# A two-layer attention and expert kernel: second layer held until batch twelve, expert tiles split into half units

## The chip, the cores and the metric

The kernel runs on one core of one Trainium2 chip. The time is device microseconds (us) of one execution; three runs of the kernel before gave 1881.14 us as median (1880.64 to 1886.14). TensorE (PE) multiplies matrices, VectorE (DVE), ScalarE (ACT) and GpSimd (POOL) do the rest, SyncE (SP) issues most DMAs; each engine works through its own instructions in order, and semaphores tie them together.

## The reference, cut to what matters

16 batches of 112 rows of 256 numbers pass through two layers. Each layer is a cross attention with 16 heads over 375 keys, then a block of experts.

```
x = x + tanh(g) * L0_xattn(layernorm(x), ctx)      # softmax over all 375 keys
x = x + tanh(g) * L0_ffn(layernorm(x))             # 8 experts, each row goes to its best 2
x = x + tanh(g) * L1_xattn(layernorm(x), ctx)      # softmax over the 32 best keys of each row
x = x + tanh(g) * L1_ffn(layernorm(x))             # 16 small experts, best 4, computed densely

L0_ffn:  h = relu(x @ W1[e] + b1[e]);  y = h @ W2[e] + b2[e];  sum over the row's two experts, weighted
```

All numbers are float32. W1[e] is 256x1024 and W2[e] 1024x256, 1 MB each.

## The kernel before, in words

**Slots.** An attention batch is 14 slots of 128 query rows (one slot, one score tile of 128x375), worked in pairs. A slot is written here as (batch, slot), so (9, 0) is the first slot of batch 9. In an even slot TensorE makes the scores of both slots of the pair (line 635); VectorE takes their maxima (line 1104 in the first layer, lines 1107 and 1108 in the second), GpSimd negates them, ScalarE takes exponentials out of the score banks (lines 820 and 823), GpSimd scales, TensorE transposes (line 644) and ScalarE copies back. The second layer also needs the 32 best keys of each row: `select` on VectorE, eight instructions of some 0.5 us for each row tile of a slot, rounds 0 and 1 in the even slot and 2 and 3 in the odd one. The other stages of a batch (projections, norms, output, experts of the second layer) hang on fixed slots through the table `PLAN`.

**Experts of the first layer.** The batches are done in three groups (6, 6 and 4). When a group's attention is through, VectorE works out the rows' places (BASE0, BASE), GpSimd scatters the rows by expert into memory (PUT, in three parts), SP loads the first rows and weights (ROWS), and the rows are worked as tiles of 128: 18, 18 and 14 tiles, numbered 0 to 49. A tile is a transpose of its rows (R), a first product in two halves (U0, U1, line 779, out to `hT` through ScalarE), and a second product (D, line 786). Then GpSimd gathers the rows back (GET, three parts) and VectorE adds them to x (ADD). The second layer can take a batch once its group is added (`done`).

**The order.** All engines run the same list of steps, which `program` makes before anything runs: a step holds at most one slot of each layer, one unit of expert work and one event (BASE, PUT, GET ...). In a step an engine does the scores and maxima first, then the slots' other work, then the expert unit, then the event. `expert_units` says what a unit is: D of tile i-2, both halves of tile i-1, R of tile i. `program` keeps a count of TensorE's and VectorE's work in a pair of steps (tables `TENSOR` and `VECTOR`, in tenths of a us) and puts a unit (`UNIT`) or a first-layer slot beside the second layer only where TensorE's count is below VectorE's plus `BIAS`. Where the second layer isn't due (its next group not added), the first layer and the units go on without it. `free` keeps the first layer from running further than slot 8 of the second batch of the next group, until the group is dispatched.

**Buffers.** `w1`, `w2` and the rows (`xrow`) are held twice, by the tile's parity; `xT` and `hT` once. PSUM has two banks `mb` for everything but scores and transposes; they are taken in turn in program order, so a stage waits for the evacuation of the stage two before it. The score banks `sc` are one pair for each layer; while the first layer is alone it uses both in turn (`WIDE`).

**Queues.** SP's loads of weights stand in its order at the stage that frees the buffer: rows at R, first weights at U1, second weights at D, where SP then waits for the finished rows and stores them. The gathers write into the odd weight buffers.

## Time and profile before

| what | us |
|---|---|
| median of three runs | 1881.14 |
| the profiled execution's own time | 1889.67 |
| its span in the trace | 1887.8 |
| PE busy | 1456.8 (77%) |
| DVE busy | 1201.2 (64%) |
| ACT busy | 883.1 (47%) |
| POOL busy | 899.3 (48%) |

Busy times are of one execution; a matmul is pipelined, so TensorE's busy time is no measure of its peak. The granted clock of TensorE was 0.848 of full speed over the span. The shares are an average over stages: first layer alone, first layer beside expert tiles, both layers, second layer beside tiles, second layer alone. A window of the trace that starts and ends at a maximum of VectorE holds a whole number of pairs of slots, so the time of a slot in each stage can be read from it.

### The profile page before, as it was taken

Reading aid. Unit: us, or ns where it says so; the run is one execution under the profiler, and the core shown is the slowest. Engines: PE = TensorE matmul, PEld = TensorE weight load, DVE = VectorE, ACT = ScalarE, POOL = GpSimd, SP = SyncE. Lnnn points to the kernel's source line nnn. Section 1 sums busy time; section 2 is a strip of 40 time slices with the busy share of each in tenths; the row PEclk is TensorE's granted clock in tenths of the full one; section 3 lists DMA queues with packets and bytes.
Section 4 is the critical chain, followed back from the end, with each engine's and each line's share of the span. In section 5 each row is a group of like instructions: output and inputs, shape, how many; then the busy total and the mean of one; then the engine's idle time right before and its main releaser. Section 6 shows DMA issues by size and latency. Waiting matters only on the chain.

```text
span 1887.8 us, 30704 instructions
## 1 busy us (share of the span) xinstructions
PE 1456.8 (77%) x9750; PEld 1059.2 (56%) x9750; DVE 1201.2 (64%) x3809; ACT 883.1 (47%) x2662; POOL 899.3 (48%) x1320
## 2 busy tenths in 40 slices
PE   5888859996777887779989667769888566757665
PEld 3655548885454555468768545448676344434443
DVE  2333411012698988854472099984778799999994
ACT  4767624543665555445554344434444244334431
POOL 4657552123575656553343455453344544444443
PEclk9989869997887978789989877779998777787787
DMA  5000048872000000336636200047632100000000
GB/s 204 15 12 18 10 166 266 272 264 64 9 12 15 12 9 11 114 99 236 216 100 207 92 1 12 3 156 230 206 122 77 33 3 9 11 11 3 9 3 5
DMA packets 56931, 156.60 MB, mean 83 GB/s; under 512 B 14946, under 2 KB 36052, under 8 KB 43604
## 3 DMA queue, kind: packets, MB, share of 16 engines
q1 hardware_dynamic: 53700, 147.30, 23.6%
q0 software_dynamic: 3072, 7.34, 1.2%
q8 instruction: 80, 1.31, 0.3%
q14 instruction: 79, 0.65, 0.1%
HBM read 140.20 MB, written 14.42 MB: 82 GB/s over the span
## 4 chain that ended last, share of the span: by engine, by line
DVE 35%; PE 34%; POOL 12%; issue 9%; ACT 4%; POOLq 3%; DVEq 3%; DMA 1%; ACTq 0%
DVE rest L1126 15%; PE mb L779 10%; DVE tops L1134 9%; PE mb L786 9%; POOL etile L971 4%; PE sc L635 4%; PE tb L644 2%; PE mb L740 2%; POOL rden L978 2%; DVE tops L1107 2%; PE mb L688 2%; DVE tops L1108 2%; ACT hT L913 2%; PE mb L658 1%; POOLq L979 1%
## 5 line engine op out<-in xcount | busy, mean ns | idle before, releaser
L971 POOL TENSOR_TENSOR etile<-etile,rden 128x375 f32<-128x375 f32 x448 | 354.7, 813 | 44.3 <-issue 14.7
L1126 DVE MATCH_REPLACE8 rest<-tops,rest 128x375 f32<-128x375 f32 x672 | 354.7, 533 | 0.2 <-issue 0.2
L988 POOL TENSOR_TENSOR etile<-etile,rest 128x375 f32<-128x375 f32 x224 | 215.1, 981 | 277.0 <-DVE rest L1126 273.0
L644 PE MATMUL tb<-ident,etile 128*125 128x128 f32 x1344 | 270.5, 329 | 95.6 <-POOL etile L971 93.3
L644 PEld LDWEIGHTS tb<-ident,etile 128*125 128x125 f32 x1344 | 212.0, 220 | 225.0 <-issue 207.2
L1134 DVE MAX8 tops<-rest 128x8 f32<-128x375 f32 x672 | 332.9, 537 | 0.0
L1104 DVE TENSOR_REDUCE top<-sc 128x2 f32<-128x750 f32 x112 | 104.7, 935 | 348.6 <-PE sc L635 348.2
L843 ACT ACTIVATE pT<-tb 125x384 f32<-125x384 f32 x448 | 212.9, 499 | 139.3 <-PE tb L644 138.2
L823 ACT ACTIVATE etile<-sc,negm 128x375 f32<-128x375 f32 x224 | 129.3, 577 | 193.4 <-POOL negm L966 193.3
L786 PE MATMUL mb<-w,hT 128*128 128x256 f32 x800 | 186.8, 388 | 9.2 <-ACT qt L892 2.8
L779 PEld LDWEIGHTS mb<-xT,w 128*128 128x128 f32 x1600 | 186.3, 192 | 4.7 <-DVE out_row L1233 0.8
L779 PE MATMUL mb<-xT,w 128*128 128x128 f32 x1600 | 187.0, 276 | 1.3 <-ACT kT L863 0.5
L635 PE MATMUL sc<-kT,qs 32*128 32x375 f32 x512 | 142.4, 637 | 46.5 <-ACT etile L823 37.8
L820 ACT ACTIVATE etile<-sc,negm 128x375 f32<-128x375 f32 x224 | 127.6, 585 | 92.1 <-POOL negm L966 91.9
L786 PEld LDWEIGHTS mb<-w,hT 128*128 128x128 f32 x800 | 151.7, 194 | 32.7 <-ACT qt L892 3.3
L913 ACT ACTIVATE hT<-mb,b 128x128 f32<-128x128 f32 x400 | 114.0, 368 | 103.7 <-PE mb L779 103.7
L966 POOL TENSOR_SCALAR negm<-top 128x2 f32<-128x2 f32 x112 | 25.3, 226 | 277.9 <-DVE top L1104 276.9
L635 PE MATMUL sc<-kT,qt 64*128 64x375 f32 (+1 forms) x384 | 123.6, 587 | 34.4 <-ACT etile L823 25.6
L688 PE MATMUL mb<-ctxT,wk 128*128 128x375 f32 x256 | 122.5, 613 | 20.1 <-DVE X L1178 16.9
L1107 DVE MAX8 tops<-sc 128x8 f32<-128x375 f32 x112 | 61.0, 545 | 106.4 <-PE sc L635 105.5
L694 PE MATMUL mb<-wv,ctxT 128*125 128x256 f32 x384 | 101.9, 404 | 29.0 <-DVE X L1178 24.1
L1006 POOL TENSOR_TENSOR yrow<-yrow,b 128x256 f32<-128x256 f32 x50 | 36.4, 728 | 182.4 <-ACT yrow L919 182.3
(167 smaller groups left out, 2219.4 us busy)
## 6 DMA issues: line engine op xcount, KB each, us to landing
w<-in_w SPq DMA_DIRECT2D x100, 1024.0 KB, 5.0
ctxT<-in_ctxT SPq DMA_DIRECT2D x32, 375.0 KB, 3.0
b<-in_b SPq DMA_DIRECT2D x50, 128.0 KB, 4.3
xrow<-tile_rows SPq DMA_DIRECT2D x50, 128.0 KB, 4.4
tile_out<-yrow SPq DMA_DIRECT2D x50, 128.0 KB, 5.0
tile_rows<-w SPq DMA_DIRECT2D x3, 768.0 KB, 12.9
out_x<-out_row SPq DMA_DIRECT2D x16, 112.0 KB, 1.9
X<-in_x SPq DMA_DIRECT2D x1, 1680.0 KB, 10.3
```

The costliest lines, as they stand in the source:

```text
L635: pe.matmul(sc[banks_of(layer, serial(step, layer))[0]][:, i, 0:KEYS], who, kT[layer][rows, c, :], start=True, stop=True)\
L644: mm = pe.transpose(tb[k][0:KCH, t * P:(t + 1) * P], etile[layer][g % RING][:, t * KCH:(t + 1) * KCH], ident[:])
L688: mm = pe.matmul(m[:, 0:KEYS], w[layer, "k"][:, c, oc * P:(oc + 1) * P], ctxT[layer][:, c, :], start=(c == 0), stop=(c == DC - 1))
L779: mm = pe.matmul(m[:, i * TILE:(i + 1) * TILE], w1[arg % 2][:, c, at:at + P], xT[:, c, :], start=(c == 0), stop=(c == DC - 1))
L786: mm = pe.matmul(m[:, 0:D], hT[:, i, :], w2[arg % 2][:, i, :], start=(i == 0), stop=(i == FT - 1))
L823: act.activation(e[:], src[:, s % 2, 0:KEYS], ACT.Exp, bias=bias_s, scale=SCALE)\
L843: act.activation(dst, src, ACT.Copy).then_inc(t_copied[k], 1)
L913: a = act.activation(hT[:, j, :], m[:, i * TILE:(i + 1) * TILE], ACT.Relu, bias=b1t[arg % 2][:, j:j + 1])
L971: pool.tensor_tensor(e[:], e[:], rden[layer][:, s:s + 1].broadcast_to([P, KEYS]), ALU.mult)\
L988: pool.tensor_tensor(e[:], e[:], rest[(g + i) % RESTS][:], ALU.subtract)
L1126: ins = dve.match_replace(z[:], top[:, 8 * r:8 * r + 8], z[:] if r else e[:], 0.0)
L1134: linked(dve.max(tops[:, s + i, 8 * r + 8:8 * r + 16], rest[(g + i) % RESTS][:]))
```

## The change

`HOLD` keeps the second layer's preparation back until the first layer's next slot is past (12, 0). `expert_units` now yields half units: U0 of a tile with D of the tile before, then R of the next tile with U1 of this one; so D stands between the two halves of the next tile's first product, and the transposed rows `xT` and the hidden rows `hT` are held twice. Where the second layer isn't due, a step takes two half units (`DENSE`). The planner counts 37 for a half unit and decides for a pair of steps at once; a surplus on either engine is carried over. The first weights are loaded in two halves, each as soon as that half is evacuated. One empty step stands ahead of BASE and six behind ROWS (`REST_B`, `REST_R`). PUT, GET and ADD are parted by batch, ADD in three events, and the second layer may go on after the first. The norms' output `xn` is held for each use.

```diff
-UNIT = 76
-BIAS, EXTRA = 30, 9999
+REST_B, REST_R, REST_A = 1, 6, 0
+UNIT, DENSE = 37, 2
+BIAS, BIAS0, FORGET = 30, 30, 300
+HOLD = 12, 0
...
 def expert_units(g):
     tiles = range(START[g], START[g + 1])
-    for i in range(len(tiles) + 2):
-        unit = []
-        if i >= 2:
-            unit.append(("D", tiles[i - 2]))
-        if 1 <= i <= len(tiles):
-            unit += [("U0", tiles[i - 1]), ("U1", tiles[i - 1])]
-        if i < len(tiles):
-            unit.append(("R", tiles[i]))
-        yield unit
+    yield [("R", tiles[0])]
+    for i, t in enumerate(tiles):
+        yield [("U0", t)] + [("D", s) for s in tiles[:i][-1:]]
+        yield [("R", s) for s in tiles[i + 1:i + 2]] + [("U1", t)]
+    yield [("D", tiles[-1])]
...
+def part_of(g, part):
+    first = [FIRST[g] + SIZES[g] * i // PUTS for i in range(PUTS + 1)]
+    return range(first[part], first[part + 1])
...
-            self.waiting = [("GET", (self.g, i)) for i in range(PUTS)] + [("ADD", self.g)]
+            self.waiting = [("GET", (self.g, i)) for i in range(PUTS)] + [None] * REST_A \
+                + [("ADD", (self.g, i)) for i in range(PUTS)]
...
+        if event and event[0] == "ADD" and event[1][1] == 0:
+            self.done = self.g
...
         due = bool(one) and due_now(back, *one[min(count, len(one)) - 1])
+        if due and one[0][0] < 0 and back.slots and back.slots[0] <= HOLD:
+            due = False
...
+            for first in mine:
+                zero = back.slot()
+                unit = [stage for _ in range(DENSE) for stage in back.unit()]
+                yield Step(None, zero, unit, back.events())
+            continue
...
+        while more < min(len(mine), len(back.units)) and tensor < vector + BIAS:
+            more, tensor = more + 1, tensor + UNIT
+        beside = count == 1 or tensor < vector + BIAS0
...
+        tensor, vector = max(tensor, vector - FORGET), max(vector, tensor - FORGET)
...
-        xT = sb("xT", [P, DC, TILE])
-        hT = sb("hT", [P, FT, TILE])
+        xT = [sb(f"xT{k}", [P, DC, TILE]) for k in both]
+        hT = [sb(f"hT{k}", [P, FT, TILE]) for k in both]
...
-            def load_up(t):
+            def load_up(t, half):
...
-                    if stage == "U1" and more:
+                    if stage in ("U0", "U1") and more:
                         wait_turn(sp, (None, stage), m_evacuated, turns)
-                        load_up(arg + 2)
+                        load_up(arg + 2, int(stage[1]))
...
-                    dve.wait_ge(mix_landed, due(mix_landed, 16 * SIZES[arg] * TOP))
+                    g, part = arg
+                    mine = part_of(g, part)
+                    dve.wait_ge(mix_landed[part], due(mix_landed[part], 16 * len(mine) * TOP))
```

TensorE in the first group's tiles, beside the first layer alone. Before (`w2` is D, `w1` the halves of the first product, `xrow` R, the last digit the buffer by the tile's parity):

```order
L786 MATMUL mb1<-w2_0,hT 128x256 x8
L779 MATMUL mb0<-xT,w1_1 128x128 x8
L779 MATMUL mb1<-xT,w1_1 128x128 x8
L769 MATMUL mb0<-ident,xrow0 128x128 x2
L635 MATMUL sc1<-kT0,qs0 128x375 x2
L644 MATMUL tb1<-ident,etile0_5 125x128 x3
L786 MATMUL mb1<-w2_1,hT 128x256 x8
L779 MATMUL mb0<-xT,w1_0 128x128 x8
L779 MATMUL mb1<-xT,w1_0 128x128 x8
L769 MATMUL mb0<-ident,xrow1 128x128 x2
```

And now:

```order
L780 MATMUL mb1<-ident,xrow0 128x128 x2
L791 MATMUL mb0<-xT1,w1_1 128x128 x8
L791 MATMUL mb1<-xT0,w1_0 128x128 x8
L798 MATMUL mb0<-w2_1,hT1 128x256 x8
L653 MATMUL tb0<-ident,etile0_2 125x128 x3
L697 MATMUL mb1<-ctxT0,wk0 128x375 x2
L780 MATMUL mb0<-ident,xrow1 128x128 x2
L791 MATMUL mb1<-xT0,w1_0 128x128 x8
L791 MATMUL mb0<-xT1,w1_1 128x128 x8
L798 MATMUL mb1<-w2_0,hT0 128x256 x8
```

A step still holds one tile's work, but the second product now follows the other tile's first half, and the transposes come first.

TensorE in the second group's last tiles. Before, at tiles 31 to 33, only the first layer stands between the tiles (`etile0`, `ctxT0`):

```order
L786 MATMUL mb0<-w2_0,hT 128x256 x8
L779 MATMUL mb1<-xT,w1_1 128x128 x8
L779 MATMUL mb0<-xT,w1_1 128x128 x8
L769 MATMUL mb1<-ident,xrow0 128x128 x2
L644 MATMUL tb1<-ident,etile0_4 125x128 x3
L688 MATMUL mb0<-ctxT0,wk0 128x375 x2
L786 MATMUL mb1<-w2_1,hT 128x256 x8
L779 MATMUL mb0<-xT,w1_0 128x128 x8
L779 MATMUL mb1<-xT,w1_0 128x128 x8
L769 MATMUL mb0<-ident,xrow1 128x128 x2
```

And now, at the second group's middle tiles, the second layer's slots stand between the halves (`sc1<-kT1,qs1` are its scores, `wq1` and `hid` its stages):

```order
L791 MATMUL mb1<-xT0,w1_0 128x128 x8
L798 MATMUL mb0<-w2_1,hT1 128x256 x8
L653 MATMUL tb1<-ident,etile1_0 125x128 x3
L780 MATMUL mb1<-ident,xrow1 128x128 x2
L791 MATMUL mb0<-xT0,w1_0 128x128 x8
L644 MATMUL sc1<-kT1,qs1 128x375 x2
L653 MATMUL tb0<-ident,etile1_1 125x128 x3
L719 MATMUL mb1<-xqT1,wq1 128x112 x2
L765 MATMUL mb0<-ident,hid 128x112 x4
L791 MATMUL mb1<-xT1,w1_1 128x128 x8
L798 MATMUL mb0<-w2_0,hT0 128x256 x8
```

The tile's work is spread over two steps, and the second layer goes on beside it. By the list of steps, the second layer starts after first-layer slot (12, 0) where it started after (8, 13); it then has 16 slots beside the first layer, 4 alone, 12 beside the first layer and tiles, 46 beside tiles 24 to 35, two steps without it (first-layer slots (14, 6) and (14, 7), the second group's return), 34 beside the first layer, 12 alone, 23 beside tiles 36 to 47, 15 beside the last ones, two empty steps, and goes on from (11, 8) alone. Before, it stood still after slot (5, 7) for ten first-layer slots.

VectorE at the first group's return. Before (`X<-w1_1` and `X<-w2_1` are the add, `top0` the first layer's maxima, `stats1Q` the second layer's first norm):

```order
L1210 COPY count<-mb1 1x8
L1246 SCALAR_TENSOR_TENSOR X<-w1_1,w_of,X 112x256 x4
L1246 SCALAR_TENSOR_TENSOR X<-w2_1,w_of,X 112x256 x2
L1246 SCALAR_TENSOR_TENSOR X<-w1_1,w_of,X 112x256 x4
L1246 SCALAR_TENSOR_TENSOR X<-w2_1,w_of,X 112x256 x2
L1066 TENSOR_TENSOR bqm1<-bq1,own 128x12
L1104 TENSOR_REDUCE top0<-sc1 128x2
L1137 BN_STATS stats1Q<-X 112x6
```

And now:

```order
L1222 COPY count<-mb1 1x8
L1115 TENSOR_REDUCE top0<-sc1 128x2
L1259 SCALAR_TENSOR_TENSOR X<-w1_1,w_of,X 112x256 x4
L1115 TENSOR_REDUCE top0<-sc0 128x2
L1259 SCALAR_TENSOR_TENSOR X<-w1_1,w_of,X 112x256 x4
L1259 SCALAR_TENSOR_TENSOR X<-w2_1,w_of,X 112x256 x4
L1115 TENSOR_REDUCE top0<-sc1 128x2
L1148 BN_STATS stats0Q<-X 112x6
```

The add is in three parts, first-layer maxima stand between them, and the second layer's first norm no longer follows.

## Rows read from the trace of the kernel before

**Rows 1.** The page's slices: VectorE's busy tenths in 40 equal parts.
```profile
DVE  2333411012698988854472099984778799999994
```

**Rows 2.** Windows: us; PE, PEld, DVE, ACT, POOL busy (instructions); clock; DMA share; GB/s.
```profile
48.30:199.70 151.40, 131.65 (x1071) 89.08 (x1071) 56.83 (x145) 106.04 (x332) 98.19 (x165) 0.92 0.05 14
265.60:441.30 175.70, 167.33 (x1167) 148.06 (x1168) 16.67 (x43) 79.88 (x265) 41.19 (x67) 0.99 0.71 234
441.30:470.70 29.40, 16.80 (x106) 9.93 (x104) 7.02 (x23) 8.87 (x28) 14.71 (x17) 0.69 0.18 52
...
809.70:924.30 114.60, 106.22 (x777) 89.89 (x776) 53.63 (x162) 57.60 (x188) 49.45 (x74) 0.96 0.56 187
993.20:1092.50 99.30, 76.88 (x491) 63.43 (x489) 23.28 (x64) 39.27 (x127) 37.12 (x51) 0.87 0.43 138
...
1268.50:1330.60 62.10, 57.52 (x415) 50.63 (x416) 26.70 (x90) 29.53 (x96) 17.98 (x23) 1.00 0.72 236
1342.50:1467.90 125.40, 108.46 (x699) 83.65 (x698) 106.02 (x349) 62.13 (x185) 53.42 (x74) 0.92 0.32 105
...
1534.70:1788.10 253.40, 169.96 (x952) 107.88 (x952) 244.68 (x805) 100.80 (x277) 120.11 (x165) 0.76 0.03 9
...
484.20:1887.80 1403.60, 1062.45 (x6922) 762.99 (x6912) 1083.27 (x3498) 627.63 (x1855) 675.05 (x947) 0.83 0.21 68
```

**Rows 3.** Windows, line 1104 alone (first layer's maxima, one for two slots): VectorE busy (count).
```profile
48.30:199.70 151.40, 32.85 (x35) 0.92 0.05 14
```

**Rows 4.** Windows, line 1107 alone (second layer's maxima, one for two slots).
```profile
484.20:563.70 79.50, 4.32 (x8) 0.83 0.04 11
...
809.70:924.30 114.60, 2.78 (x5) 0.96 0.56 187
...
1092.50:1149.80 57.30, 2.74 (x5) 0.83 0.01 3
1149.80:1219.10 69.30, 3.79 (x7) 0.75 0.03 8
1219.10:1254.30 35.20, 1.62 (x3) 0.65 0.47 162
1268.50:1330.60 62.10, 1.67 (x3) 1.00 0.72 236
1342.50:1467.90 125.40, 6.57 (x12) 0.92 0.32 105
1467.90:1506.80 38.90, 1.65 (x3) 0.79 0.14 40
1534.70:1788.10 253.40, 15.14 (x28) 0.76 0.03 9
1569.60:1887.80 318.20, 16.75 (x31) 0.76 0.02 7
```

**Rows 5.** Windows, line 779 alone (first product, 32 a tile): PE busy, PEld busy.
```profile
809.70:924.30 114.60, 33.71 (x288) 33.50 (x288) 0.96 0.56 187
1268.50:1330.60 62.10, 22.41 (x192) 22.38 (x192) 1.00 0.72 236
```

**Rows 6.** Windows, line 786 alone (second product, 16 a tile): PE busy, PEld busy.
```profile
809.70:924.30 114.60, 29.45 (x128) 23.80 (x128) 0.96 0.56 187
1268.50:1330.60 62.10, 22.08 (x96) 17.86 (x96) 1.00 0.72 236
```

**Rows 7.** Timeline around tiles 47 to 49: start, us, engine, line, out<-in, [idle before <-releaser].
```profile
1434.70 0.38 PE L769 MATMUL mb<-ident,xrow 128*128 128x128 f32 x2
...
1437.48 0.90 PE L635 MATMUL sc<-kT,qs 32*128 32x375 f32 x4 [0.98 <-ACT etile L823]
...
1438.45 0.56 DVE L1107 MAX8 tops<-sc 128x8 f32<-128x375 f32 x1 [2.97 <-PE sc L635]
```

**Rows 8.** Timeline, the first two of twelve gathers of the first group's return.
```profile
445.32 1.07 POOL L1039 DMA_INDIRECT w<-tile_out,row_of  x1 [2.83 <-issue]
446.70 0.94 POOL L1039 DMA_INDIRECT w<-tile_out,row_of  x1 [0.30 <-issue]
```

More of the change, by code:

```diff
@@ L207, in events @@
             else:
-                self.done, self.g, self.stage = self.g, self.g + 1, "attend"
-        return [event]
+                self.g, self.stage = self.g + 1, "attend"
+        return [event] if event else []
     def unit(self):
@@ L306, in __init__ @@
     def __init__(self):
-        self.n, self.at = 0, {}
+        self.n, self.at, self.up, self.rows = 0, {}, {}, {}
     def __call__(self, *name):
@@ L368, in build @@
         vz = [sb(f"vz{l}", [KCH, KC, PAIRS, 3 * DK]) for l in both]
-        xn = [sb(f"xn{l}", [SEQ, D]) for l in both]
+        xn = {(l, k): sb(f"xn{l}{k}", [SEQ, D]) for l in both for k in "QF"}
         xqT = [sb(f"xqT{l}", [P, DC, SEQ]) for l in both]
@@ L461, in build @@
         rstd_ready = sem("rstd_ready")
-        xn_ready = sem("xn_ready")
+        xn_ready = {(l, k): sem(f"xn_ready{l}{k}") for l in both for k in "QF"}
         ldiff_ready = sem("ldiff_ready")
@@ L477, in build @@
         x_scattered = sem("x_scattered")
-        w1_landed = [sem(f"w1_landed{k}") for k in both]
+        w1_landed = [[sem(f"w1_landed{k}_{half}") for half in both] for k in both]
         w2_landed = [sem(f"w2_landed{k}") for k in both]
@@ L481, in build @@
         y_stored = [sem(f"y_stored{k}") for k in both]
-        mix_landed = sem("mix_landed")
+        mix_landed = [sem(f"mix_landed{i}") for i in range(PUTS)]
         mix_added = sem("mix_added")
@@ L766, in run @@
                 if stage == "R":
+                    turns.rows[arg] = turns.at[None, stage]
                     pe.wait_ge(xrow_landed[arg % 2], due(xrow_landed[arg % 2], 16))
```

116 lines of the change are left out of this document (54 added, 62 removed).

## The prediction

> **What bounds the kernel now.** I read the busy digits by slice first, then windows laid from one VectorE maximum to another, then the waits inside them. The digits show two regimes: VectorE at 0 to 4 tenths in the first ten slices, at 8 or 9 from the twelfth on, with holes in slices 18 to 23 and 28 [rows 1]. A window from the second layer's first maximum (484.2) to the end puts a number on the holes: 1403.6 us with VectorE busy 1083.3, so 320 us idle [rows 2].
>
> What a slot costs in each regime (two slots to each counted maximum):
> - First layer alone: 151.4 us for 35 pairs, 2.163 a slot, TensorE busy 87% [rows 2, 3].
> - Second layer alone: 253.4 us for 28 pairs, 4.525 a slot, VectorE busy 97%: VectorE bounds it [rows 2, 4].
> - Both layers without tiles: 57.3 us for 5 pairs, 5.73 a slot; while the first layer only finishes, 69.3 for 7, 4.95 [rows 4].
> - Second layer with a tile in every slot: 62.1 us for 6, TensorE busy 93% at granted clock 1.00, VectorE 43%: TensorE bounds it [rows 2, 4].
> - Second layer with six tiles in 24 slots: 125.4 against 108.6 without, so 2.8 a tile [rows 2, 4].
> - Both layers with a tile in every slot: 114.6 for 10 [rows 2, 4].
>
> A tile on TensorE: 22.41 / 6 = 3.74 for the first product, 22.08 / 6 = 3.68 for the second, 0.38 for the transposes, 7.8 in all [rows 5 to 7]. With that, a second-layer slot takes (62.1 − 46.8) / 6 = 2.55 of TensorE, waits included, and a slot of both layers (114.6 − 9 × 3.74 − 8 × 3.68 − 10 × 0.38) / 10 = 4.77 [rows 2, 5 to 7].
>
> The largest hole is the window 993.2 to 1092.5: 99.3 us with VectorE busy 23.3 [rows 2]. The second layer stands still there after slot (5, 7), since batch 6 needs the second group's experts, whose tiles 30 to 35 are still being worked off beside the first layer.
>
> **The hold.** The second layer's preparation moves from first-layer slot (9, 0) to (12, 1). Up to the first group's end little moves: dispatch is one slot later (2.2), three more first-layer slots stand ahead of tile 0 (6.5, of which two then lie ahead at the end too), and the dense stretch gets back some of the 8.4 us that TensorE idles in it [rows 2]. I take its end 4 us later, with the first layer at slot (8, 12) instead of (8, 10). The return: before, 29.4 us for four slots worth 8.7 [rows 2], so 20.7 lost: VectorE's add waits for all 12 gathers, which GpSimd issues about 1.25 us apart [rows 8], 15 us. Now the three adds follow in three slots and the first layer moves between; GpSimd's 15 us and the 2.8 it waits for the store stay [rows 8], less what the first layer leaves it free over six slots, 13.0 − 3 × 98.19 / 35 = 4.6 [rows 2, 3]: 13.2 lost. Slot (9, 0) is then at 441.3 + 4 + 4.3 + 13.2 = 463, 8 earlier than the 470.7 before. Three batches at 42 × 2.163 = 90.9, one slot, 2.2, and the 13.5 us that preparation took (470.7 to 484.2): the second layer's first maximum at 569 instead of 484. The hold costs 85.
>
> **Second layer from there, by slots** (112 to batch 8, 50 to slot (11, 8)):
> 1. 16 slots of both layers, as the first 8 pairs before, 79.5 [rows 4], and the dispatch's extra, 35.2 − 6 × 4.525 = 8.1 [rows 4]: 87.6.
> 2. 4 slots alone: 18.1.
> 3. 12 slots of both layers with 6 transposes, 11 half first products, 5 second products; TensorE bounds: 12 × 4.77 + 2.3 + 20.6 + 18.4 = 98.5.
> 4. 46 slots alone with 12 transposes, 25 halves, 13 second products. VectorE's floor is 208.2, TensorE's sum 46 × 2.55 + 46.8 + 47.8 + 4.6 = 216.5; at 2.8 a tile it is 243.9. The cause of the 2.8: the whole tile stands in one slot, and ScalarE's exponentials for the pair queue behind its evacuations; the next scores then wait for ScalarE 0.98 and VectorE for the scores 2.97 [rows 7]. Now 5.5 us of it stand in one slot and 2.2 in the next, so I take 1.8 a tile, nearest to that row: 231.2.
> 5. The return at (5, 7): between the 11.7 that the last return lost (38.9 for 6 slots [rows 4]) and 20.7 [rows 2]: 17. Only two first-layer slots stand alone here now; the 99.3 us hole is gone.
> 6. 34 slots of both layers: 20 × 5.73 + 69.3 = 183.9.
> 7. 12 slots alone with a dispatch: 54.3 + 8.1 = 62.4. The six added empty steps let the scatter land under them.
> 8. 23 slots with 11 tiles, one every two slots; TensorE bounds: 58.7 + 4.6 + 41.1 + 36.8 = 141.2 (VectorE's floor 104.1).
> 9. 15 slots with the last 3.5 tiles: 67.9 + 6.3 = 74.2.
> 10. The last return: near the 11.7 before, with the same 8 gathers and two slots over them instead of three: 13.
> 11. From (11, 8) to the end, unchanged: 318.2 [rows 4].
>
> Sum 1245.3, on 569: a span of 1814 against 1887.8. So 1403.6 becomes 1245, 158 less, for 85 paid. The profiled execution's own time was 1889.67, 1.9 over its span; the median of the runs, 1881.14, is 6.7 under the span. I predict 1814 − 6.7 = 1807.
>
> **Edits at nothing.** The first layer scores in both pairs of banks while alone, now for 87 pairs instead of 66; that is the pace of 2.163 and stays. GpSimd's scatters and gathers are grouped by batch, as many as before. The norm's output held per use takes waits off VectorE; where it bounds, it idles 8.7 us in 56 slots [rows 2], so the gain lies between 0 and 0.16 a slot; I take 0. The first weights in two halves: same bytes, the DMA engines busy 0.71 of the dense stretch [rows 2], 6.9 us a tile of 9.8; each half is asked for nearly two tiles ahead, which hides it. If the halves took half as long again for their half of the bytes, 6.9 would become 8.6, still under a tile; at twice, 10.3, and some 10 us more in 18 tiles. I take 0 and keep 10 as the other end.
>
> Behind the second product SP waits for GpSimd's bias add; the next loads of weights and rows queue behind that, as before; a tile every two slots leaves 12 us for it.
>
> **A rule on regimes.** The windows show a first-layer slot costing 5.73 − 4.525 = 1.2 beside the second layer and 2.163 alone [rows 2 to 4], so each of the 43 slots that the hold takes from beside it loses 0.96: 41 in all, which the sum above holds already. The Trainium skill (Perfetto Trace Analysis, Optimization Strategy) says that a kernel whose bounding engine changes over time may gain by interleaving those regimes. By that rule the hold is a loss, 1881 + 41 = 1922 if it stood alone, and the tiles carried on beside the second layer are the gain.
>
> **Rivals.**
> - Slower: a half tile delays a pair as much as a whole one. Each tile of steps 4, 8 and 9 then costs 62.1 / 6 − 4.525 = 5.8 over its slots, the price of the dense row: 282, 168 and 88, so 92 more, 1899. It decides from 74 us more, 2.7 a tile on all 27. Against it: whole tiles spaced four slots cost 2.8 already. 6%.
> - Slower: the hold isn't repaid. Its 41 us are lost and the 99.3 us hole stays: 1881 + 41 = 1922. For it, the price of a slot; against it, the hole stays only if tiles 30 to 35 still run without the second layer, and in the order of the program they stand between its slots. This is the outcome by the Trainium skill's rule on regimes (Perfetto Trace Analysis, Optimization Strategy). 2%.
> - More: tiles hide wholly under VectorE. Step 4 at 216.5, step 9 at 67.9, step 8 without TensorE's idle of 0.77 a slot (62.1 − 57.5 over 6 [rows 2]) at 123.5: 39 less, 1768. For it: the split is 5.5 and 2.2, under a pair's 9. 17%.
> - Next to nothing: some of the first rival, some of this; 4%.
>
> **How the numbers follow.** The forecast, between 1785 and 1845, has 61%; the stretch from there to 1875, where returns cost 20.7 and the tiles 2.8 to 4, 10%. Each run here can be told from no change at about 0.3%, 5.6 us. Faster: 61 + 10 + 17 = 88%; within 0.3%: 4%; slower: 8%. All terms at their low ends (first layer −8, step 3 −10, returns −7, the third rival's 39) give 1743; at their high ends (first layer +8, step 3 +10, step 4 at 2.8 a tile +13, step 6 at +5, step 8 at the dense row's price +26, step 9 +4, returns +4) 1877. 8 in 10 lie within 1762 to 1862.
>
> **What would show it.** First maximum of the second layer near 569; no stretch of 50 us with VectorE under half busy from there on; a span from that maximum to slot (11, 8) of about 927 against 1085; tile slots of step 4 near 5.0 us; TensorE at granted clock 0.9 or over in steps 3 and 8. Wrong would be: pairs with a tile still at 12 us or more, a wait of TensorE for weights, or the returns over 25 us each.

## The result and the profile after

The changed kernel takes 1902.65 us (median of 4 runs, 1897.73 to 1907.62), against 1881.9 for the kernel before in the same rounds: a ratio of 1.0106, with a 95% interval of 1.0074 to 1.0139. It is 1.1% slower. The forecast was 1807 us, 5% below the measured time, and a faster kernel.

The profiled execution took 1907.62 us, its span 1905.9. The page of the changed kernel has for VectorE, in tenths of 40 slices:

```profile
DVE  2333410002435874478878588999865788999994
```

Against [rows 1], the deep hole of slices 18 to 23 is gone, as forecast, but from slice 13 to slice 25 no nine stands. The hole has been spread, not filled.

Windows of the changed kernel, laid as in the forecast from one VectorE maximum to another (us; busy us of PE, PEld, DVE, ACT, POOL with instructions; granted clock; DMA share; GB/s). Two bounds are no maxima: 1063.9 is where VectorE's work on slot (5, 7) ends, and 1503.4 is halfway through the pair of (10, 6). In order: steps 1, 3, 4, 5, 6, 8 and 11 of the forecast.

```profile
579.80:683.40 103.60, 72.42 (x394) 46.52 (x395) 77.76 (x247) 48.70 (x147) 61.44 (x88) 0.74 0.22 71
...
701.10:825.70 124.60, 105.25 (x633) 80.09 (x634) 62.03 (x200) 55.34 (x172) 47.85 (x71) 0.87 0.30 97
825.70:1063.90 238.20, 203.63 (x1412) 162.14 (x1413) 201.50 (x657) 112.55 (x341) 102.78 (x142) 0.95 0.40 128
1063.90:1088.30 24.40, 10.62 (x53) 7.91 (x51) 5.09 (x10) 5.72 (x19) 15.31 (x19) 0.71 0.25 75
1088.30:1290.30 202.00, 139.19 (x978) 95.95 (x979) 179.93 (x578) 93.76 (x273) 108.88 (x155) 0.77 0.03 8
...
1348.80:1503.40 154.60, 135.20 (x900) 111.30 (x896) 101.85 (x334) 70.57 (x218) 57.74 (x78) 0.94 0.54 171
...
1584.60:1905.90 321.30, 203.38 (x1163) 128.44 (x1163) 283.77 (x939) 114.81 (x312) 143.65 (x192) 0.76 0.03 8
```

Beside the forecast, with a kernel that differs by one number (E1 below: the second layer starts one slot later):

| stretch of the second layer | forecast | changed | E1 |
|---|---|---|---|
| first maximum, (0, 0) | 569 | 579.8 | 579.4 |
| step 1, both layers | 87.6 (16 slots) | 103.6 (16) | 96.5 (16, the last without the first layer) |
| step 2, alone | 18.1 | 17.7 (4) | 13.0 (3) |
| step 3, both and tiles | 98.5 (12) | 124.6 (12) | 115.8 (13) |
| steps 4 and 5, to (5, 8) | 248.2 | 262.6 | 257.6 |
| step 6, (5, 8) to (8, 0) | 183.9 | 202.0 | 190.4 |
| steps 7 to 10, to (11, 8) | 290.8 | 294.3 | 280.1 |
| step 11, to the end | 318.2 | 321.3 | 325.1 |
| from (0, 0) to the end | 1245.3 | 1326.1 | 1278.5 |

The second layer starts 95.6 us later than before (579.8 for 484.2) and gets back 77.5 (1326.1 for 1403.6 [rows 2]). The forecast had 85 and 158. What is missing stands in steps 1, 3, 4 to 5 and 6, 75 us in all, and in the first maximum, 11.

In steps 3 and 6 VectorE's even slots wait for scores, 46.3 and 10.0 us in all. In the order of the program one thing differs there from the kernel before: the hold lets the second layer begin at first-layer slot (12, 1), so that **the slots of the two layers meet differently**. In both steps both layers' even slots stand in the same step, where in the kernel before an even slot of one stood with an odd one of the other; and in step 6 slots of the same number meet, (6, 0) with (15, 0), so that the stages which hang on a slot fall together for both layers. The timeline of the changed kernel shows step 6's longest wait, ahead of slot (6, 2) (start, us, engine, line, out<-in, [idle before <-releaser]; L697 makes keys, L644 scores):

```profile
1139.72 1.55 PE L697 MATMUL mb<-ctxT,wk 128*128 128x375 f32 x4
...
1143.33 2.87 PE L697 MATMUL mb<-ctxT,wk 128*128 128x375 f32 x4 [2.05 <-ACT hidT L915]
...
1146.13 1.14 PE L644 MATMUL sc<-kT,qs 32*128 32x375 f32 x8
...
1147.37 0.56 DVE L1118 MAX8 tops<-sc 128x8 f32<-128x375 f32 x1 [5.46 <-PE sc L644]
```

The keys of both layers stand in a row ahead of the scores of both, and VectorE waits 5.46 us. In E1, at the same slot of the second layer, TensorE goes by fours:

```profile
1106.00 1.62 PE L644 MATMUL sc<-kT,qs 32*128 32x375 f32 x4
...
1109.73 2.73 PE L697 MATMUL mb<-ctxT,wk 128*128 128x375 f32 x4
1112.39 0.90 PE L644 MATMUL sc<-kT,qs 32*128 32x375 f32 x4
```

The pair of (6, 0) takes 14.6 us in the change and 11.8 in E1. A shared step isn't dear as such: the pair of (6, 4), beside (15, 4), takes 10.1 us in the change and 10.0 in E1.

### The profile page after: what moved, and what is told of

The parts are those of the page before. It is cut to its first block, busy times and chain, and to the rows that moved or that the text cites. A ratio compares the mean times of both kernels' runs of the same rounds, so it can differ in the third digit from the quotient of the medians.

```text
span 1905.9 us, 31334 instructions
## 1 busy us (share of the span) xinstructions
PE 1463.0 (77%) x9750; PEld 1065.3 (56%) x9750; DVE 1207.1 (63%) x3809; ACT 880.4 (46%) x2662; POOL 900.8 (47%) x1320
## 4 chain that ended last, share of the span: by engine, by line
DVE 33%; PE 30%; POOL 13%; issue 10%; ACT 7%; POOLq 3%; DVEq 2%; DMA 1%; ACTq 0%
DVE rest L1137 15%; PE mb L791 9%; DVE tops L1145 9%; PE mb L798 9%; POOL etile L982 5%; PE sc L644 5%; POOL rden L989 2%; DVE tops L1118 2%; DVE tops L1119 2%; PE tb L653 2%; POOLq L990 2%; POOL w L1050 1%; ACT etile L835 1%; PE mb L667 1%; ACT qt L904 1%
## 5 line engine op out<-in xcount | busy, mean ns | idle before, releaser
L855 ACT ACTIVATE pT<-tb 125x384 f32<-125x384 f32 x448 | 216.9, 499 | 198.9 <-PE tb L653 196.8
L791 PE MATMUL mb<-xT,w 128*128 128x128 f32 x1600 | 216.7, 295 | 38.7 <-ACT xnT L894 11.0
L791 PEld LDWEIGHTS mb<-xT,w 128*128 128x128 f32 x1600 | 204.8, 208 | 49.9 <-ACT xnT L894 13.1
L798 PE MATMUL mb<-w,hT 128*128 128x256 f32 x800 | 188.4, 390 | 11.8 <-DVE out_row L1245 4.8
L644 PE MATMUL sc<-kT,qs 32*128 32x375 f32 x512 | 132.9, 606 | 43.9 <-ACT etile L832 18.8
L644 PE MATMUL sc<-kT,qt 64*128 64x375 f32 (+1 forms) x384 | 132.1, 595 | 30.6 <-ACT etile L835 26.9
L697 PE MATMUL mb<-ctxT,wk 128*128 128x375 f32 x256 | 121.7, 610 | 9.3 <-DVE lrow L1195 5.1
L1137 DVE MATCH_REPLACE8 rest<-tops,etile 128x375 f32<-128x375 f32 x224 | 117.5, 532 | 0.0
L667 PE MATMUL mb<-pT,vz 125*32 125x112 f32 x3072 | 94.1, 276 | 23.3 <-ACT pT L855 23.3
```

The source lines that it names most:

```text
L644: pe.matmul(sc[banks_of(layer, serial(step, layer))[0]][:, i, 0:KEYS], who, kT[layer][rows, c, :], start=True, stop=True)\
L697: mm = pe.matmul(m[:, 0:KEYS], w[layer, "k"][:, c, oc * P:(oc + 1) * P], ctxT[layer][:, c, :], start=(c == 0), stop=(c == DC - 1))
L791: mm = pe.matmul(m[:, i * TILE:(i + 1) * TILE], w1[arg % 2][:, c, at:at + P], xT[arg % 2][:, c, :], start=(c == 0), stop=(c == DC - 1))
L798: mm = pe.matmul(m[:, 0:D], hT[arg % 2][:, i, :], w2[arg % 2][:, i, :], start=(i == 0), stop=(i == FT - 1))
L855: act.activation(dst, src, ACT.Copy).then_inc(t_copied[k], 1)
L1137: ins = dve.match_replace(z[:], top[:, 8 * r:8 * r + 8], z[:] if r else e[:], 0.0)
```

## The experiments

Times are medians; the ratio is to the kernel before, timed in the same rounds, with its 95% interval. A stretch is named by slots of the second layer and runs from the start of one maximum to that of another.

| | kernel | us | ratio |
|---|---|---|---|
| | the change | 1902.65 | 1.0106 (1.0074 to 1.0139) |
| E1 | change, start one slot later | 1861.01 | 0.9865 (0.9843 to 0.9887) |
| E2 | before, start one slot later | 1913.67 | 1.0144 (1.0109 to 1.0180) |
| E3 | change without the hold | 1897.83 | 1.0053 (1.0032 to 1.0073) |
| E4 | before with the hold | 1897.88 | 1.0066 (1.0040 to 1.0091) |
| E5 | change, one slot earlier | 1878.84 | 0.9972 (0.9958 to 0.9987) |
| E6 | change, two slots earlier | 1902.25 | 1.0097 (1.0063 to 1.0131) |
| E7 | E1 with whole tiles | 1874.26 | 0.9942 (0.9911 to 0.9974) |
| E8 | E1 without twelve scatters | 1850.07 | 0.9837 (0.9807 to 0.9868) |
| E9 | change, seven rests | 1897.42 | 1.0071 (1.0048 to 1.0094) |
| E10 | E1, groups 0 and 1 whole | 1865.46 | 0.9907 (0.9888 to 0.9926) |
| E11 | E1, group 0 whole | 1849.84 | 0.9819 (0.9799 to 0.9840) |
| E12 | change, start in batch 13 | 1879.27 | 0.9998 (0.9975 to 1.0021) |
| E13 | change, halves by rule | 1907.21 | 1.0101 (1.0077 to 1.0126) |
| E14 | E11, halves by rule | 1864.17 | 0.9883 (0.9864 to 0.9902) |
| E15 | E11, the rule turned round | 1873.14 | 0.9930 (0.9908 to 0.9953) |
| E16 | E11, scatters in six steps | 1860.96 | 0.9878 (0.9855 to 0.9900) |
| E17 | E11, so for group 1 alone | 1849.47 | 0.9822 (0.9802 to 0.9842) |

**E1, one slot later.**

```diff
-HOLD = 12, 0
+HOLD = 12, 1
```

> The changed kernel with its second layer held one slot longer (to slot 2 of batch 12 instead of slot 1) and nothing else. Theory P (parity): the hold of the change puts both layers' even slots into the same step, so that two scores, two maxima and two exponentials bunch up; stretches with both layers cost 60 us more than predicted because of it. One slot more swaps the parity, so 1845 to 1865 us, and TensorE's score waits on ScalarE's exponentials and VectorE's waits on scores in these stretches fall by more than half. Theory T (half tiles cost what whole tiles cost): no difference, 1897 to 1910 us. Theory H (the hold itself is not repaid): 2 to 5 us slower, 1905 to 1912 us.

1861.01 us: by the ratios 2.4% below the change, for one slot, and within theory P's range. Windows of E1: step 3, step 6, steps 7 to 10.

```profile
689.00:804.70 115.70, 97.80 (x668) 77.55 (x668) 68.14 (x215) 57.66 (x181) 52.53 (x76) 0.93 0.38 120
1062.30:1252.70 190.40, 144.58 (x961) 94.78 (x961) 177.15 (x576) 95.00 (x272) 103.60 (x148) 0.74 0.03 10
1252.70:1532.80 280.10, 233.98 (x1540) 181.74 (x1540) 221.73 (x727) 125.15 (x377) 129.08 (x173) 0.90 0.43 137
```

VectorE is busy nearly as long in step 6 (177.15 us for 179.93, beside 33 first-layer slots for 34) and idles 13.3 us for 22.1. What it waits for there (engine, line, releaser: us in all, times, longest), first in the change, then in E1:

```profile
DVE tops L1118 <- PE sc L644: 18.8, 5, 8.8
```

```profile
DVE top L1115 <- PE sc L644: 3.2, 2, 1.9
DVE tops L1118 <- PE sc L644: 2.3, 2, 1.3
```

Of the 18.8 us, 8.8 stand ahead of the window's first maximum, in the return. Inside the step 10.0 us are left for the 5.5 of E1, so these waits hold 4.5 of the 8.8 us. In step 3 the waits for scores hardly fall, from 46.3 us to 41.4. So theory P had the time, but its sign, these waits down by more than half, didn't come. From (0, 0) to (1, 0), with 14 slots of both layers in either, E1 takes 87.7 us for 90.2. And steps 7 to 10, where the second layer runs alone, gain 14.2, which the first layer can't explain. Both were taken up below.

**E2, the kernel before with its start one slot later**, so that its even slots coincide.

```diff
+        if due and one[0][0] < 0 and back.slots and back.slots[0] <= (9, 0):
+            due = False
```

> The kernel before with its second layer held back by one slot only (first layer at slot 1 of batch 9 when it starts, instead of slot 0), which puts both layers' even slots into the same step in the two stretches where both layers run; nothing else is changed. Theory P: 97 slots with both layers, 48 pairs, at 1.0 to 2.0 us more a pair: 1930 to 1980 us. Theories T and H: one slot's delay, 1880 to 1892 us.

1913.67 us, 1.4% slower: 27 us for one slot's delay, outside both ranges, with P's sign. The places speak against P as a price for each shared step. In the two whole batches from (1, 8) to (3, 8) each of the 14 pairs shares its step, and they take 166.6 us, for 167.8 in the kernel before. Most of the loss stands elsewhere: 7.2 us from (0, 0) to (1, 8), 4.3 at the dispatch and the tiles from (3, 8) to (5, 6), and 6.3 from (8, 0) to (11, 8), where the second layer is alone.

**E3 and E4, the change without its hold, and the hold alone.** E3: `HOLD = 9, 0`. E4: the two lines of E2 with `(12, 1)`, in the kernel before. In both the even slots stand apart.

> The changed kernel with the hold moved from batch 12 to the start of batch 9, where the second layer starts as early as the kernel before starts it, and with both layers' even slots in different steps; tiles are still in halves with buffers held twice. Theory P: the early start by itself moves little, 1850 to 1885 us. Theory T: the tiles cost what they did before, 1875 to 1895 us. Theory H: the whole loss was the hold, so this is the best of the kernels that start with tiles in halves, below 1860 us and at least 20 us below the kernel with the hold one slot longer.

> The kernel before (whole tiles, one set of buffers) with its second layer held to slot 2 of batch 12, in the order in which the layers' even slots stand in different steps. It is the hold alone. Theory P: the hold alone costs or gains little, 1865 to 1900 us. Theory H: the hold's delay of some 85 us at the second layer's start is repaid only in part, 1905 to 1930 us. Theory T says nothing of the hold, and expects this kernel at the changed kernel's time, 1895 to 1910 us.

Each alone makes the kernel slower: 1.0053 and 1.0066. In E3 the second layer reaches (5, 6) in 467.5 us from its first maximum, for 509.0 before; but then it stands still for 136.8 us, for 99.3 [rows 2], because the tiles that it waits for are no further. In E4 the first maximum is 96 us late and 89 of them are won back. Together, with the start one slot later (E1), they win 1.35%. Not all of it is the halves: E7 below has the hold and whole tiles like E4, and stands at 0.9942 for E4's 1.0066. So what else the change holds (the planner, the empty steps, the parted add, `xn` held per use) is worth 1.2% beside a hold, and the halves 0.8%. E4 and E7 also differ in which slots meet, and no run here parts the rest of the change.

**E5 and E6, the two slots on the other side.** `HOLD = 11, 13` (even slots apart) and `HOLD = 11, 12` (together).

> The changed kernel with its second layer starting beside slot 0 of batch 12 (one slot earlier than in the change), which like the kernel one slot later puts the layers' even slots into different steps. Theory P (parity): within 10 us of the 1861 of the kernel one slot later, so 1852 to 1870 us. Rival S (the one slot later happened to suit the place of the dispatch or of the tiles, and parity has no part): no reason for a gain, 1890 to 1910 us.

> The changed kernel with its second layer starting beside slot 13 of batch 11, two slots earlier than in the change, so that the layers' even slots share a step again. Theory P: as slow as the change, 1893 to 1912 us, although its two neighbours on either side with the other parity are near 1861. Rival S: a time between or beside its neighbours, 1855 to 1885 us.

Four neighbouring starts thus give 1902, 1879, 1903, 1861: together, apart, together, apart. The alternation is P's; the size isn't the same, 23 and 45 us by the ratios. From (5, 8) to (8, 0) the four agree with it to a tenth: 202.1, 190.5, 202.0, 190.4. So do steps 7 to 10: 294.2, 279.8, 294.3, 280.1. E5 loses its 18 us against E1 between (0, 0) and (5, 8): the stretch from (1, 4) to (5, 8) takes 395.0 us, for 396.7 in the change and 378.2 in E1.

These four hold only two meetings in step 6: (14, 8) with (5, 8) in the change and E6, (14, 9) in E1 and E5. And E6 parts sharing a step from which slots meet in step 3. It has the change's first-layer slots (13, 8) to (14, 5) and the change's tile units, step for step, with the even slots together as there; only the second layer is two slots further, (1, 8) to (2, 5) instead of (1, 6) to (2, 3):

```profile
701.10:810.40 109.30, 88.79 (x656) 72.57 (x657) 62.50 (x198) 53.35 (x166) 48.64 (x71) 0.88 0.35 109
```

These 12 slots take 109.3 us, for 124.6 in the change.

**E7, whole tiles.** E1 with the units of the kernel before.

```diff
-UNIT, DENSE = 37, 2
+UNIT, DENSE = 76, 1
...
 def expert_units(g):
...
+            unit += [("U0", tiles[i - 1]), ("U1", tiles[i - 1])]
```

> The kernel held one slot longer (1861 us) with its tiles worked whole again: both halves of the first product of a tile and the second product of the one before stand in one step, one such unit a step in the dense stretch, each charged 76 instead of 37 in the plan; the buffers stay held twice. Theory half (a half tile delays a pair less than half of a whole one): 20 to 40 us slower, 1880 to 1902 us, most of it between slots (1, 4) and (5, 6) and between (8, 0) and (11, 8) of the second layer. Theory T (a half costs what a whole one costs, the gain of this kernel over the one before is the parity and the dispatch): 1855 to 1867 us.

1874.26 us, 13 more than E1: less than the theory of halves had, more than none. It is a balance of larger terms: with whole tiles the first maximum comes 6.5 us earlier, (1, 4) to (5, 8) is 25.1 faster, with ten first-layer slots fewer done beside it, and steps 7 to 10 are 42 slower.

**E8, the dispatch.** E1 without the second group's twelve indirect scatters.

```diff
-                    for b in part_of(g, part):
+                    for b in part_of(g, part) if g != 1 else ():
...
```

The second group's tiles then work on the first group's rows, so the output differs; two waits on the scatters' count are set to match.

> The kernel held one slot longer (1861 us) without the 12 indirect scatters of the second group's rows (that group's tiles then work on the first group's rows, so its output differs from the reference). Theory G: the second layer's first batch costs some 14 us more than forecast because GpSimd's 12 scatters of 0.97 us each, and 0.27 us ahead of each, stand in its queue ahead of the negated maxima that the exponentials wait for. Without them the stretch from (0, 0) to (1, 0) falls from 88 to 73 to 78 us and the kernel to 1845 to 1852 us. Rival: the scatters are hidden, the stretch is slow for the first layer's gate and ranking: 1857 to 1864 us, stretch at 85 to 90 us.

1850.07 us, 11 less than E1, and (0, 0) to (1, 0) falls from 87.7 to 73.7: theory G, at its price. GpSimd's timeline in E1 shows the mechanism:

```profile
640.39 1.07 POOL L1040 DMA_INDIRECT tile_rows<-kept,row_of  x1 [0.17 <-issue]
641.77 0.95 POOL L1040 DMA_INDIRECT tile_rows<-kept,row_of  x1 [0.30 <-issue]
643.02 0.94 POOL L1040 DMA_INDIRECT tile_rows<-kept,row_of  x1 [0.30 <-issue]
644.27 0.94 POOL L1040 DMA_INDIRECT tile_rows<-kept,row_of  x1 [0.31 <-issue]
645.28 0.24 POOL L977 TENSOR_SCALAR negm<-tops 128x2 f32<-128x2 f32 x1
645.69 0.97 POOL L1040 DMA_INDIRECT tile_rows<-kept,row_of  x1 [0.17 <-issue]
```

Four issues, some 1.25 us apart, stand ahead of a negated maximum (L977), without which no exponential starts. In the stretch's windows, first of E1, then of E8, the price is seen on TensorE too:

```profile
579.40:667.00 87.60, 63.38 (x350) 40.06 (x350) 66.23 (x216) 40.11 (x120) 51.11 (x75) 0.68 0.24 77
```

```profile
581.50:655.10 73.60, 52.88 (x356) 34.57 (x356) 66.02 (x216) 41.18 (x125) 41.28 (x65) 0.79 0.24 76
```

GpSimd is busy 9.8 us less; TensorE 10.5 us less, for as many matmuls, at a granted clock of 0.79 for 0.68 (of 2.4 GHz; the lower level is 1.2).

**E9, seven empty steps behind a dispatch** instead of six, in the change: the even slots part after the dispatch, the start stays.

```diff
-REST_B, REST_R, REST_A = 1, 6, 0
+REST_B, REST_R, REST_A = 1, 7, 0
```

> The changed kernel with seven empty steps after a dispatch instead of six. The second layer is then one slot further when the second group's tiles begin, so the even slots still share a step in the first stretch of both layers, but no longer in the two later ones (beside the tiles, and from slot (5, 8) on); the last group's tiles begin at slot (8, 12), an even one, as in the change, and not at an odd one as in the kernel held one slot longer. Theory P (sharing a step costs, place by place): slots (5, 8) to (7, 0) fall from 128.7 to about 117 us, the stretch beside tiles from 10.4 to about 8.9 us a slot, and slots (9, 6) to (10, 4), where the second layer is alone with tiles, stay at 90.5, since there it is the slot at which the tiles begin that matters; 1870 to 1888 us. Rival F (the first stretch decides, or only the sum of both): all three stay as in the change, 1895 to 1912 us; or all three fall, 1855 to 1868 us.

All three stretches came out as P had them: 116.9 from (5, 8) to (7, 0) (for 128.7), 8.8 us a slot beside tiles (for 10.4), 90.1 from (9, 6) to (10, 4). The whole didn't: 1897.42. Windows of E9: steps 3, 4 (44 slots here, 46 in the change), 6, and 7 to 10.

```profile
702.40:816.60 114.20, 98.80 (x708) 77.07 (x707) 66.98 (x213) 58.46 (x182) 52.45 (x76) 0.91 0.39 122
816.60:1066.80 250.20, 210.10 (x1365) 167.02 (x1364) 194.50 (x634) 113.75 (x345) 100.26 (x138) 0.92 0.37 117
1085.70:1276.30 190.60, 141.19 (x961) 92.83 (x961) 177.08 (x576) 94.27 (x272) 103.02 (x148) 0.77 0.03 10
1276.30:1573.80 297.50, 242.15 (x1545) 188.09 (x1545) 225.60 (x730) 125.34 (x378) 131.15 (x175) 0.88 0.41 129
```

What step 3 wins, step 4 gives back: it takes longer for two slots fewer. So where the first layer stands sets the price of step 6 (some 11.5 us) and part of step 3's, and something else sets that of steps 4 and 7 to 10.

**E10 and E11, whole tiles by group.** `WHOLE = (0, 1)` and `WHOLE = (0,)` in E1: these groups' tiles are units as in E7, one in a step of the dense stretch, the others halves.

> The kernel held one slot longer (1861 us) with the tiles of the first two groups worked whole and those of the last group in halves. Whole tiles brought the second layer to slot (8, 10) 28 us earlier, with the last group's dispatch nine slots later; halves got through the last group's stretch, (8, 10) to (11, 8), 41 us faster. If the two add up except for the later dispatch: 1838 to 1856 us. Rival: the last group's halves, begun 10 slots later, don't fit under the slots that are left, and slot (11, 8) waits as long as with whole tiles: 1865 to 1876 us.

> The kernel held one slot longer (1861 us) with only the first group's tiles, those of the dense stretch, worked whole. With whole tiles all through, slot (8, 12) of the first layer came 13.5 us earlier and the second layer's first maximum 6.6 us earlier. So 1847 to 1858 us if halves in the dense stretch cost TensorE its idle time there; 1858 to 1864 us if the return takes it back.

E10, at 1865.46 us, is its rival: the last group's halves begin ten slots later and slot (11, 8) comes 41.2 us after (11, 6). What VectorE waits for there, from the waits of E10 between 1500 and 1541 us:

```profile
DVE X L1271 <- DMA w<-tile_out,row_of: 29.5, 2, 28.1
```

E11 is the fastest of all, 1849.84 us, 1.8% below the kernel before. Its dense stretch, from (7, 6) to (8, 12) of the first layer, takes 168.3 us, for 182.5 in E1, but whole units leave a tile for behind it: from the first transpose to the last second product it is 174.4 for 183.2. The first maximum comes 12.7 us earlier, of which 1.8 stand already at first-layer slot (7, 0).

**E12, the start in batch 13.** `HOLD = 13, 1`.

> The changed kernel with its second layer starting beside slot 2 of batch 13, 14 slots later than the kernel held one slot longer (1861 us), even slots in different steps. The dispatch of the second group then stands beside 6 slots of both layers instead of 20. Theory G (the dispatch's scatters cost 14 us beside both layers): 1845 to 1862 us, with the second group's tiles begun some 40 us earlier. Rival H (the later start is not repaid): each of 14 slots loses the 1 us or so that a slot of the first layer saves beside the second, and 14 us are not won: 1866 to 1885 us.

1879.27 us: this is rival H. The first maximum comes 47.2 us later than in E1 and 27.7 of them are won back.

**E13, E14 and E15, which half stands in the even slot.** Beside the second layer a unit is taken only where it fits:

```diff
-            yield Step(first, zero, back.unit() if i < more else (), back.events())
+            fits = bool(back.units) and (count == 1 or i == (0, 1)[back.units[0][-1][0] in ("R", "U1")])
+            unit, left = (back.unit(), left - 1) if left and fits else ((), left)
+            yield Step(first, zero, unit, back.events())
...
```

`left` starts at `more`, and a unit that finds no place is taken off the count again. E13 is the change with it, E14 is E11 with it, E15 E11 with `(1, 0)`.

> The change itself, with its own start (the layers' even slots in the same step), and one rule more: beside the second layer, a unit that begins with the first half of a tile's first product (and the second product behind it) goes only into a slot with maxima, an even one, and the unit with the transposes and the second half only into an odd one. Theory A (which half stands in the even slot has a price of its own, 1.0 to 1.6 us a unit, 12 units in the last group's stretch, some 12 in the two stretches before): slots (8, 0) to (11, 8) fall from 294 to about 280 us, slots (5, 8) to (8, 0), without tiles, stay at 200 or so, and the kernel falls by 20 to 35 us, to 1868 to 1885 us. Rival L (all of it was the layers' even slots in one step): nothing falls, 1895 to 1910 us.

> The fastest kernel so far (whole tiles in the dense stretch, second layer one slot later, 1850 us) with the rule that the first half stands in an even slot. Six of its units in the stretch from slot (2, 4) to (5, 7) and one in the last are moved by it. Theory A: 7 units at 1.0 to 1.6 us, so 1839 to 1845 us. Rival L: 1848 to 1852 us.

> The same kernel with the rule turned round: the first half only in an odd slot, the transposes and the second half only in an even one. Theory A: some 31 units at 1.0 to 1.6 us against the kernel with the rule the right way round: 1872 to 1892 us. Rival L: 1848 to 1855 us.

E13 didn't move (1907.21) and E14 lost 14 us on E11, so as a rule for the plan theory A failed; E15's 1873.14 lies inside A's range, but only 9 us above E14. The price of the order can be read all the same, pair by pair, in steps 7 to 10. A pair is what lies between two maxima:

| pair of the second layer holds | the change | E11 | E14 | E15 |
|---|---|---|---|---|
| first half even, second half odd | 10.7 (2) | 12.7 (11) | 12.8 (11) | |
| second half even, first half odd | 13.9 (10) | | | 14.1 (10) |
| steps 7 to 10 | 294.3 | 279.8 | 280.0 | 299.1 |

VectorE's waits for scores over those steps, in the change, E1 and E15:

```profile
DVE tops L1118 <- PE sc L644: 59.0, 15, 8.2
```

```profile
DVE tops L1118 <- PE sc L644: 49.9, 14, 8.4
```

```profile
DVE tops L1134 <- PE sc L660: 67.7, 18, 8.2
```

These means take in different places. From (9, 0) to (10, 4), where nearly every pair has a whole tile, the kernels with the first half even take 118.4 to 118.8 us (E1, E5, E11, E13, E14) and those with it odd 128.2 to 129.4 (the change, E6, E9). So the order of the halves has a price, 1.0 us a pair with a whole tile in it, 9 of the 14 us between the change and E1 in these steps; 7 more stand behind (10, 4), at the last tiles and the return, and 2 are lost ahead of (9, 0). But a rule that forces the order also makes pairs with one half where the plan would have had two or none. In E13 six such pairs stand in steps 7 to 10, at 13.1 and 9.9 us, and these steps take 297.2 us although every half stands where A wants it; in E14 the middle, (1, 4) to (5, 8), takes 390.9 us for 378.3 in E11.

E15 also settles step 3. From (1, 6) to (2, 4) it has the change's tile units slot for slot, the halves in the change's order, and as many first-layer slots, each one slot further:

```profile
680.60:783.90 103.30, 90.20 (x629) 69.40 (x630) 63.69 (x202) 54.03 (x168) 48.67 (x71) 0.95 0.37 118
```

That is 103.3 us for the change's 124.6. So 21 us of step 3 are the first layer's place by itself. TensorE is busy 15 us less there for nearly as many matmuls, at a granted clock of 0.95 for 0.87, and idles 6 us less.

**E16 and E17, the scatters spread.** Six steps with two scatters and three empty ones, instead of three with four and six empty ones; in E16 for all groups, in E17 for the second alone.

> The fastest kernel so far (whole tiles in the dense stretch, second layer one slot later, 1850 us, 0.982 of the kernel before) with each dispatch's scatters in six steps of two instead of three of four, and three empty steps behind them instead of six, so that the length of a dispatch and the order of all else stay. Leaving the 12 scatters out gave 14.0 us in the stretch from (0, 0) to (1, 0). If it is the four in a row that hold up the negated maxima (burst): that stretch falls from 87.5 to 78 to 82 us, and the kernel to 0.976 to 0.980 of the kernel before, some 1840 to 1846 us. If it is their sum of 15 us on GpSimd's queue (sum): 85 to 89 us, and 0.981 to 0.983.

> The fastest kernel (1850 us, 0.982 of the kernel before) with the scatters of the second group alone in six steps of two, three empty steps behind them; the first and the last group keep three steps of four and six empty ones, since with scatters in six steps all through the first tile of the dense stretch waited 15.6 us for its rows. If the 10.6 us won between (0, 0) and (1, 0) were the burst of four: 76 to 80 us there again, the dense stretch as in the fastest kernel, and 0.974 to 0.979 of the kernel before. If they were an effect of the later dense stretch: 0.981 to 0.983.

E16's median is 11 us above E11, with runs between 1846.24 and 1861.95 us. The profiled run is the fastest of them, so why the median is higher isn't shown. In that run the stretch from (0, 0) to (1, 0) fell to 76.9 us, but the first tile waited for its rows; TensorE's waits in E16 between 252 and 320 us:

```profile
PE mb L792 <- DMA xrow<-tile_rows: 15.6, 1, 15.6
```

E17 left that out and has 78.1 us there, as the burst theory had it, yet no other time than E11: 4.8 of the 9.4 us come back in the four slots behind, and the first maximum is 6.5 later, of which 2.6 stand already at first-layer slot (7, 0). From (0, 0) to (1, 4) E11, E17 and E8 take 104.6, 100.0 and 90.8 us. Spreading wins 4.6 of the 14; that the rest is the sum of the scatters on GpSimd's queue is likely, but no run shows it apart.

## Why the prediction was wrong

The direction was wrong, and no rival held the cause. By its steps:

- **Step 6, 183.9, took 202.0.** This is the step that failed: it took over the price of a slot of both layers, 5.73 [rows 4], as if it were a property of the two layers. It is the price where certain slots meet. The hold, which the prediction followed slot by slot, changed which slots meet, and the order of the program showed it. With (14, 9) beside (5, 8) E1, E5 and E9 give 190.4 to 190.6, with (14, 8) the change and E6 give 202.0 and 202.1: 11.6 us for one slot, shown. Of the 6.5 us beyond 183.9 that remain in E1, 2.4 stand in the first 20 slots (117.0 for 114.6). The 5.73 came from five pairs; over two whole batches, (1, 8) to (3, 8), the kernel before takes 5.99 a slot.
- **Step 3, 98.5, took 124.6**, by the same step: 4.77 for a slot of both layers [rows 2, 5 to 7] came from another meeting of slots. The same units take 124.6 us in the change, 109.3 in E6 and 103.3 in E15. With E15's meeting the term would have been 5 us short; 21 are where the first layer stands.
- **Why some meetings are dear is shown only in part.** Even slots sharing a step is not the rule: E6 shares them in step 3 and takes 15 us less than the change, and E2 shares them for two batches at no price. In step 6 the longest wait comes where both layers' keys stand in one row; the other pairs were not followed.
- **Step 1, 87.6, took 103.6.** The pairs' price came from a stretch without a dispatch [rows 4], and the dispatch was added at 8.1, its price where the second layer runs alone. In E1 it costs 14.0 beside both layers (E8) by GpSimd's queue. The prediction itself had asked what queues behind a moved step on GpSimd, and didn't ask it here. But 14.0 is no constant either: in the kernel before, the dispatch beside both layers, (3, 8) to (4, 0), took 40.0 us, for 33.0 at the same slots a batch earlier.
- **The first maximum, 569, came at 579.8.** The forecast had the dense stretch win back some of TensorE's idle time and end at 445.3. It lost: TensorE is idle 15.3 us between (7, 8) and (8, 12) (8.4 in [rows 2] before), and the last second product ends at 448.7. From the first transpose on, the stretch takes 181.8 us, for 175.6 before and 174.4 with whole tiles (E11). The other 7 us lie behind it, in the return and up to the first maximum.
- **Steps 4 and 5, 248.2, took 262.6**: the return 24.4 for 17, and 2.4 us a tile for the 1.8 taken (2.8 before). The number for half a tile was the right guess in kind; its size hangs on the halves' order and place. In E5 and E9 the same stretch gave back what step 3 had won, and most of E5's loss is this order. At slots (2, 12), (3, 12) and (4, 12) a pair with the second half even takes 13.0 us in E5; with the first half even it takes 10.2 in the change and E1 at (2, 12) and (3, 12), as much as without a tile. At (x, 8) it is 11.9 to 13.3 for 11.0 to 11.1. The six whole-tile pairs of E5 at these slots make 12 of the 17 us that it loses to E1 from (2, 6) to (5, 8).
- **Steps 7 to 10, 290.8, took 294.3**, near by luck: step 8 cost 13 more, 9 of them for the halves' order, and steps 7 and 10 cost 10 less.
- **Its own signs.** Pairs with a tile at 12 us or more came, in step 3 (16.5 to 26.6) and step 8 (most of them); VectorE was just under half busy in step 3 (62.0 of 124.6), a stretch that was not to be; and from (0, 0) to (11, 8) it took 1004.8 us for 927.
- **What held:** the hole at (5, 7) went (33.5 us from (5, 6) to (5, 8), for 99.3), step 2, step 9 (74.7 for 74.2) and step 11; the hold cost about what was said (95.6 for 85).

Of the rivals, "the hold isn't repaid" had 1922 and 41 us: alone, the hold costs 0.66% (E4), some 12 us, and the hole of that rival doesn't stay (42.5 us there for 99.3). E4 agrees in sign with the rule of the Trainium skill that it leaned on (Perfetto Trace Analysis, Optimization Strategy: interleaving regimes may help a kernel whose bounding engine changes), since it takes first-layer slots from beside the second layer and is slower. E1, with as long a hold, gains 1.35% by the rest of the change. "A half tile delays as much as a whole one" had 1899, near the measured time, for another reason: whole tiles cost E1 13 us (E7).

The sum of what was shown: 45 us of the 95 that the change is above the forecast go with one slot of its start (E1, by the ratios). 11.6 of them stand in step 6, and 9 are the halves' order in steps 7 to 10. Where the first layer stands is also worth 21 us in step 3 (E15; E1 holds it with other halves). Further, 14 are the dispatch beside both layers where 8 were counted, and 9 to 11 are halves in the dense stretch (E11 against E1). The rest is spread over returns and tiles.

## What to carry to other kernels

A price per slot taken from two interleaved streams holds only for the phase in which they stood, that is, for which slot of one meets which of the other. Before using it for a moved stream, list what stands in the same step before and after, stage by stage, and if the phase turns, price it apart or try both. Where two runs agree with a simple rule (here: even slots apart), look for one that keeps the rule and moves the rest: E6 did, and the rule failed. Where a start is a free number, time its neighbours: here four neighbouring starts gave 1902, 1879, 1903 and 1861 us. Splitting work finer pays beside the engine that bounds, and costs where it stands alone: whole tiles in the dense stretch and halves beside the second layer (E11) beat both kernels by 1.8 and 2.8%.

## What the runs showed of the hardware that was not expected

- An indirect DMA holds GpSimd's queue for 0.94 to 1.07 us at its issue, with 0.3 between two; twelve of them cost 14 us of a stretch and 11 of the whole kernel where their queue also feeds the critical chain (E8). Spreading them wins a third of the 14 in the stretch and nothing in the kernel (E17).
- A hold-up on another engine shows in TensorE's clock as well: without the scatters its busy time for nearly as many matmuls (356 for 350) fell from 63.4 to 52.9 us, its granted clock rising from 0.68 to 0.79.
